# Graph layer and routed feed-forward on one core: degree sums over paired adjacency chunks, with passes moved between engines

### What is the reference?

```python
x = x + gnn(layernorm(x), adj)
x = x + ffn(layernorm(x))

def gnn(x, adj):
    norm = (adj.sum(-1) + 1e-6) ** -0.5
    f_hom = (adj @ ((x @ theta) * norm)) * norm
    f_het = x @ W_h
    gate = sigmoid(x @ W_t + b_t)
    return elu(gate * f_hom + (1 - gate) * f_het)

def ffn(x):   # top 2 of 8 experts for each token, hidden width 512
    scores, idx = top_k(x @ Wg.T + bg, 2)
    p = softmax(scores)
    return sum(p[e] * (relu(x @ W1[e].T + b1[e]) @ W2[e].T + b2[e]) for e in idx)
```

### Which lines change?

VectorE adds chunks 0 and 1, and chunks 2 and 3, of each adjacency from the third batch on; the two sums lie in `w2_sb`, which is therefore loaded after the last degrees. TensorE's degree sums take chunks 4 to 7 first and then the two pair sums. POOL adds the gate's bias, except for the first batch. ScalarE scales `f_hom` (except for the first batch) and copies the degree rows. `choose_experts` comes ahead of the residual on VectorE, and `gate`, `turned_evac` and the third projection change places in their queues.

```diff
...
     QN = N // QT
+    PAIRS = 2
     GP = P // QT
...
         w2_sb = sb("w2_sb", [P, NE * H])
+        pair_sum = w2_sb[:, 0:PAIRS * N].rearrange("p (s n) -> p s n", s=PAIRS)
         ident = sb("ident", [P, P])
...
         deg_summed = sem("deg_summed")
+        pairs_added = sem("pairs_added")
         adj_0_loaded = [[sem(f"adj_0_loaded{q}") for q in range(QT)], adj_loaded[0]]
...
             step(1, 1)
-            sp.dma_start(w2_sb[:, :], w2_t).then_inc(s_wexp, 16)
             sp.dma_start(b2_sb[:, :], b2).then_inc(s_bias, 16)
...
             step(B - 3, 1, nxt3=False)
-            step(B - 2, 0, nxt2=False, nxt3=False)
+            keep(B - 3, 1)
+            sp.wait_ge(deg_rows_summed, B - 1)
+            sp.dma_start(w2_sb[:, :], w2_t).then_inc(s_wexp, 16)
+            copy_rows(B - 3, 1)
...
+            def gate_bias(b, par):
+                pool.wait_ge(proj_read, T * (b + 1))
+                held()
+                g = proj_sb[:, par, :, 2 * D:GN]
+                pool.tensor_tensor(g, g, b_gate_sb[:, :].rearrange("p (o d) -> p o d", o=1).broadcast_to((P, T, D)),
+                                   ALU.add).then_inc(gate_biased, 1)
+            pool.wait_ge(s_const, 32)
+            pool.wait_ge(gate_biased, 1)
+            gate_bias(1, 1)
+            gate_bias(2, 0)
             scatter(0, 0, 0, range(K * T))
...
             with pool.Fori(1, B // 2 - 1) as i:
+                gate_bias(2 * i + 1, 1)
                 scatter(2 * i - 1, 1, i - 1, range(K * T))
+                gate_bias(2 * i + 2, 0)
                 scatter(2 * i, 0, i, range(K * T))
+            gate_bias(B - 1, 1)
             scatter(B - 3, 1, B // 2 - 2, range(K * T))
...
                     pe.wait_ge(slots_ready, b - 2)
-                for c in range(T):
-                    if c % 2 == 0:
+                paired = 0 if isinstance(b, int) and b < 2 else PAIRS
+                parts = [c for c in range(T) if c >= 2 * paired] + [-1 - n for n in range(paired)]
+                for c in parts:
+                    if c < 0:
+                        pe.wait_ge(pairs_added, PAIRS * (b - 2) - c)
+                    if c >= 0 and c % 2 == 0:
                         pe.wait_ge(adj_loaded[par][c // 2], 16 * (r + 1))
+                    of = adj_sb[:, par, c * N:(c + 1) * N] if c >= 0 else pair_sum[:, -1 - c, :]
                     for j in range(QT):
-                        at = c * N + j * QN
-                        m = pe.matmul(deg_rows_ps[j * GP:(j + 1) * GP, :], ones_f[:, 0:GP], adj_sb[:, par, at:at + QN],
-                                      start=(c == 0), stop=(c == T - 1), skip_group_check=True)
+                        m = pe.matmul(deg_rows_ps[j * GP:(j + 1) * GP, :], ones_f[:, 0:GP], of[:, j * QN:(j + 1) * QN],
+                                      start=(c == 2 * paired), stop=(c == (-paired if paired else T - 1)),
+                                      skip_group_check=True)
                 m.then_inc(deg_rows_summed, 1)
...
                 degree_rows(b + 1, 1 - par, r + par)
+                projected_next(2)
                 turn_x1(b - 1, 1 - par, range(1, 2))
-                projected_next(2)
                 if not late:
...
         def _(act):
+            def degree_rows_evac(b):
+                act.wait_ge(deg_rows_summed, b)
+                act.activation(deg_rows[:, :], deg_rows_ps, ACT.Copy).then_inc(deg_rows_ready, 1)
             def turned_evac(b, ps=turn_ps, halves=range(2)):
...
                                    scale=roots[:, par, VAR_X, t:t + 1]).then_inc(proj_read, 1)
+            def scale_f_hom(b, par, h):
+                act.wait_ge(proj_read, T * b + (h + 1) * HALF)
+                act.wait_ge(roots_ready, b + 2)
+                if h == 1:
+                    act.wait_ge(f_hom_ready, 2 * b + 1)
+                for j in range(HALF):
+                    t = h * HALF + j
+                    m = act.activation(proj_sb[:, par, t, 0:D], proj_sb[:, par, t, 0:D], ACT.Copy,
+                                       scale=roots[:, 1 - par, DEG, t:t + 1])
+                m.then_inc(f_hom_ready, 1)
...
                 hom_evac(b - 1, 1 - par, r - 1 + par, 1)
+                scale_f_hom(b, par, 1)
                 elu_exp(b - 1, 1 - par, 1)
...
                 hom_evac(0, 0, 0, 0)
+                degree_rows_evac(1)
                 elu_exp(0, 0, 0)
...
                 hom_evac(b - 1, 1 - par, r - 1 + par, 1)
-                gate(b, par)
+                scale_f_hom(b, par, 1)
                 evac_next(0)
                 elu_exp(b - 1, 1 - par, 1)
+                gate(b, par)
                 evac_next(1)
-                turned_evac(b - 1)
+                turned_evac(b - 1, halves=range(0, 1))
+                degree_rows_evac(b + 1)
+                turned_evac(b - 1, halves=range(1, 2))
                 evac_next(2)
...
                 evac_next(5)
+                scale_f_hom(b + 1, 1 - par, 0)
                 second_norm(b - 1, 1 - par, r - 1 + par, range(HALF, T))
...
                 dve.wait_ge(x_stats_ready, b + 1)
-            def degree_rows(b):
-                dve.wait_ge(deg_rows_summed, b)
-                dve.tensor_copy(deg_rows[:, :], deg_rows_ps).then_inc(deg_rows_ready, 1)
...
+            def add_pair(b, par, r, n):
+                dve.wait_ge(adj_loaded[par][n], 16 * (r + 1))
+                dve.sem_inc(dve_waits, 1)
+                dve.tensor_tensor(pair_sum[:, n, :], adj_sb[:, par, 2 * n * N:(2 * n + 1) * N],
+                                  adj_sb[:, par, (2 * n + 1) * N:(2 * n + 2) * N], ALU.add).then_inc(pairs_added, 1)
             def gate_bias(b, par):
...
                 table(1, 0, FULL)
-                gate_bias(b, par)
                 residual(b - 1, 1 - par, 1)
...
                 combine(0, 0, 0)
-                degree_rows(1)
                 inverse_roots(0, 0, range(DEG, VAR_X1))
...
                 residual(0, 0, 0)
-                scale_f_hom(1, 1, 1)
                 row_stats(0, 0, range(0, HALF))
...
-                gate_bias(b, par)
+                add_pair(b + 1, 1 - par, r + par, 0)
                 combine(b - 1, 1 - par, 1)
+                add_pair(b + 1, 1 - par, r + par, 1)
                 first_table(range(0, 2))
...
                     x_stats(b + 2, par, r + 1)
-                degree_rows(b + 1)
                 first_table(range(3, 4))
                 inverse_roots(b, par, range(DEG, VAR_X1 + 1))
-                scale_f_hom(b + 1, 1 - par, 0)
                 combine(b, par, 0)
                 top_two(b - 1, 1 - par)
+                choose_experts(b - 1)
                 residual(b, par, 0)
                 first_table(range(4, 6))
-                choose(b - 1, 1 - par, r - 1 + par)
-                scale_f_hom(b + 1, 1 - par, 1)
+                choose_ids(b - 1, 1 - par, r - 1 + par)
                 row_stats(b, par, range(0, HALF))
...
```

### What did one profiled run look like?

One profiled execution on the slowest core, in us unless ns is written; L12 is line 12 of the kernel. 1 busy time (PEld: TensorE's weight loads), 2 busy tenths in 40 slices (PEclk: granted clock), 3 DMA queues, 4 the chain that ended last, 5 costly groups with the idle time before them and its releaser, 6 DMA issues.

```text
span 492.3 us, 15168 instructions
## 1 busy us (share of the span) xinstructions
PE 474.8 (96%) x4239; PEld 433.3 (88%) x4240; DVE 343.7 (70%) x1543; ACT 266.7 (54%) x807; POOL 266.2 (54%) x294
## 2 busy tenths in 40 slices
PE   8999999999999999999999999999999999999990
PEld 6788687878797878999999999999999999999990
DVE  3558797979797988987676765545545456777785
ACT  3243564647474747466575555555556565655550
POOL 3000007575756657577777777777454545445451
PEclk9999999999999999999999999999999999999995
DMA  7998399998878672397868887877777789899996
GB/s 260 352 404 328 132 329 349 381 354 298 290 275 287 237 272 65 107 305 200 262 188 243 245 226 220 238 240 233 213 206 201 224 283 301 270 290 323 334 325 226
DMA packets 72527, 129.43 MB, mean 263 GB/s; under 512 B 10544, under 2 KB 38960, under 8 KB 68768
## 3 DMA queue, kind: packets, MB, share of 16 engines
q1 hardware_dynamic: 60400, 106.11, 67.5%
q0 software_dynamic: 8416, 17.38, 9.7%
q10 hardware_dynamic: 3664, 5.37, 3.0%
HBM read 97.87 MB, written 22.56 MB: 245 GB/s over the span
## 4 chain that ended last, share of the span: by engine, by line
PE 85%; DVE 7%; issue 3%; DMA 2%; POOL 1%; ACT 1%; SPq 0%; DVEq 0%; POOLq 0%; ACTq 0%
PE bank L880 24%; PE bank L866 24%; PE bank L682 17%; PE bank L669 8%; PE bank L648 4%; PE bank L856 3%; PE bank L596 1%; POOL expert_out L567 1%; DMA x_t_sb<-in_x_t 1%; DMA expert_out<-adj_sb 1%; PE bank L740 1%; DVE stats L1175 1%; DMA adj_sb<-expert_out 1%; PE bank L604 1%; DVE z_sb L1299 1%
## 5 line engine op out<-in xcount | busy, mean ns | idle before, releaser
L545 POOL DMA_INDIRECT routed<-payload,slot x128 | 131.2, 1025 | 127.7 <-DVE slot L1382 77.2
L567 POOL DMA_INDIRECT expert_out<-adj_sb x135 | 130.7, 968 | 87.9 <-ACT adj_sb L1003 61.3
L866 PE MATMUL bank<-w_sb,adj_sb 128*128 x1080 | 143.6, 276 | 0.2
L880 PE MATMUL bank<-adj_sb 128*128 128x128 f32 x1080 | 142.7, 275 | 0.0
L866 PEld LDWEIGHTS bank<-w_sb,adj_sb 128*128 128x128 f32 x1080 | 131.3, 192 | 1.4 <-issue 0.6
L880 PEld LDWEIGHTS bank<-adj_sb 128*128 128x128 f32 x1080 | 131.4, 192 | 0.0
L682 PEld LDWEIGHTS bank<-proj_sb,adj_sb 128*128 128x128 f32 x960 | 115.7, 192 | 14.6 <-issue 2.7
L682 PE MATMUL bank<-proj_sb,adj_sb 128*128 128x128 f32 x960 | 119.2, 276 | 0.2 <-DVE proj_sb L1246 0.2
L1601 DVE TENSOR_SCALAR adj_sb<-bank,adj_sb 128x128 f32<-128x128 f32 x270 | 82.2, 346 | 51.6 <-PE bank L880 47.6
L1003 ACT ACTIVATE adj_sb<-adj_sb 128x128 f32<-128x128 f32 x135 | 54.2, 402 | 109.0 <-DVE adj_sb L1590 108.0
L1009 ACT ACTIVATE adj_sb<-bank,adj_sb 128x128 f32<-128x128 f32 x270 | 82.0, 353 | 0.2 <-PE bank L880 0.2
(11 more groups left out here) (154 smaller groups left out, 385.3 us busy)
## 6 DMA issues: line engine op xcount, KB each, us to landing
adj_sb<-in_w1b_t SPq DMA_DIRECT2D x135, 258.0 KB
adj_sb<-in_adj_t SPq DMA_DIRECT2D x28, 1024.0 KB, 6.7
adj_sb<-routed SPq DMA_DIRECT2D x135, 65.0 KB
adj_sb<-expert_out SPq DMA_DIRECT2D x14, 512.0 KB, 5.2
x<-in_x SPq DMA_DIRECT2D x8, 512.0 KB, 6.4
x_t_sb<-in_x_t SPq DMA_DIRECT2D x8, 512.0 KB, 5.4
adj_sb<-in_adj_t SPq DMA_DIRECT2D x8, 512.0 KB, 8.4
x<-z_sb SPq DMA_DIRECT2D x8, 512.0 KB, 4.0
```

Of the source, the lines that this page charges most:

```text
L545: pool.indirect_dma_start(routed[:, :], bass.IndirectOffsetOnAxis(ap=slot[:, par, k, t:t + 1], axis=0), payload[:, par, k, t, :], None).th ...
L567: pool.indirect_dma_start(expert_out[:, :], bass.IndirectOffsetOnAxis(ap=dest[:, s:s + 1], axis=0), y_out[:, s, :], None).then_inc(returne ...
L866: m = pe.matmul(bank[6 + (c + 1) % 2][:, 0:D], h_t[:, (c + 1) % 2, j * P:(j + 1) * P], w2_sb[:, cols(col + j * D, D)], start=(j == 0), sto ...
L880: m = pe.matmul(bank[2 * (c % 2) + half][:, j * P:(j + 1) * P], w1[:, (c + 1) % R, n * P:(n + 1) * P], rt_t[:, (c + 1) % 2, :], start=True ...
```

### How long did it take before?

| | before |
|---|---|
| median of 3 | 494.53 us |
| profiled execution, own time | 494.15 us |
| its span in the profile | 492.3 us |
| TensorE (PE) busy | 474.8 us, 96% |
| TensorE weight loads (PEld) busy | 433.3 us, 88% |
| VectorE (DVE) busy | 343.7 us, 70% |
| ScalarE (ACT) busy | 266.7 us, 54% |
| GpSimd (POOL) busy | 266.2 us, 54% |
| DMA, mean over the span | 263 GB/s |

### What did the forecast say?

The prediction took TensorE to bound the first stage: 494.5 us, less 5.5 for the pair sums, plus 0.5 for waiting on the adjacency's last quarter, gives 489.5 us, with 487.8 to 492.8 us in 8 of 10 cases.

### Faster or slower?

Run time stayed within half a per cent, up by 0.48%.

The changed kernel takes 497.03 us (median of 12, 495.27 to 497.74) beside 494.99 us (median of 12) for the kernel before: a ratio of 1.0048, 95% interval 1.0035 to 1.0061. It is slower by 2.0 us, where 489.5 us was forecast.

The account below looks back on a forecast made before the run.

Parts of the forecast that it names:

- the price of the gate's bias on POOL: POOL in the first stage: one pass of perhaps 2 us a batch, ahead of a scatter that still waits for its slots.
- The room on VectorE and POOL: First stage, 105 to 135 us: VectorE busy 25.02 and POOL 19.72 of 30.00 us, so they have room for what moves.
- a third idle: POOL in the first stage, busy 19.72 of 30.00 us, was taken to have room for one more pass a batch.
- The term of the pair sums: TensorE's degree sums, first stage: two chunks fewer save 0.92 us a batch, 5.5 us over batches 2 to 7.
- The 0.5 us for the adjacency's last quarter: TensorE's degree sums: about 0.5 us lost because the adjacency's last quarter is wanted four chunks, 1.8 us, earlier.
- The route to a slower kernel: First stage: VectorE's queue stands on an unlanded adjacency quarter, TensorE waits over 1.5 us in six steps; ScalarE adds as much.
- my likeliest case: Whole kernel: 489.5 us; faster by over 0.5% had chance 0.83.
- within 0.5%: Whole kernel: time within 0.5% of the kernel before, chance 0.12.
- slower: Whole kernel: slower than the kernel before, chance 0.05.
- The second stage: The part after the first stage: keeps its work and starts 5.5 us sooner.

### Why was the prediction wrong?

**The main cause.** The step that failed is the price of the gate's bias on POOL, which was taken to cost POOL's time only, "one pass of perhaps 2 us a batch". It takes 2.36 us there, which is near, but while it ran, VectorE finished no instruction with both operands in SBUF in any of these traces. One over 128x128 elements (`place_k`, which turns the experts chosen into slots for the routed rows) went from 0.28 to as much as 2.71 us. VectorE fell behind, TensorE waited 4.3 us for its residuals, and everything that the pair sums had gained in the first stage was lost; the 2 us beyond that came in the second stage (below). With the pass left out (and with it the bias of seven batches) and all else of the change kept, the kernel took 489.13 us beside 495.67; with the bias back on VectorE, 490.42 us beside 495.67; with memsets that occupy POOL as long in the pass's place, 489.86 us beside 494.72. The Trainium skill, page "SBUF — State Buffer", section "Who interferes with whom", states this: a VectorE instruction with two SBUF inputs contends with a GpSimd instruction that reads SBUF, and not with one that only writes it. By that section the traces agree on both halves: 2.70 us beside the reading pass, 0.28 us beside the memsets.

**The room on VectorE and POOL.** I compared busy shares and read 5 us of 30 as free on VectorE. In one step of the kernel before (108.57 to 134.16 us, 25.59 us) VectorE was busy for 21.61 us; of the 4.0 us left, half is small gaps between one instruction and the next and short pauses for its own results. What it waited for other engines was 2.0 us, in two places of its timeline:

```profile
108.57 0.17 DVE L1212 TENSOR_SCALAR under_root<-bank 128x8 f32<-128x8 f32 x1 [0.67 <-PE bank L657]
...
127.64 0.69 DVE L1299 SCALAR_TENSOR_TENSOR z_sb<-z_sb,neg_sb 128x512 f32<-128x512 f32 x1 [1.36 <-ACT neg_sb L974]
```

From these 2.0 us the change takes 0.9 by making TensorE's step shorter and gives back 0.6 by the passes it moves; 1.7 us are left, and the hold-up of up to 2.4 us does not fit. With the bias back on VectorE (1.2 us) it just fits, and there TensorE waited for a residual only twice, 1.3 us in all. In the changed kernel the second wait had shrunk to 0.23 us: VectorE had nothing left to give. This sum gives the sign and a part of the size: by it a step would be 0.7 us too long, while the step at 119 us was 1.3 us longer than with the bias on VectorE.

POOL was taken for "a third idle", and it was less than that. Its 16 scatters of a batch with the short gaps between them took 21.0 us of a step in the kernel before (98.25 to 119.21 us), which leaves 4.6 us, and not a third of the step. In the changed kernel this room is gone:

```profile
123.48 1.22 POOL L552 DMA_INDIRECT routed<-payload,slot  x1 [1.50 <-issue]
...
144.72 0.97 POOL L552 DMA_INDIRECT routed<-payload,slot  x1 [0.30 <-issue]
145.71 2.36 POOL L567 TENSOR_TENSOR proj_sb<-proj_sb,b_gate_sb 128x1024 f32<-128x1024 f32 x1
```

In this round the pass takes 2.4 us (the one at 119.62 us), the wait for the slots that come from `place_k` 1.5 us, the scatters 22.2 us: 26.1 us, the whole step. With the memsets in the pass's place the same sum is 2.8 + 0.9 + 21.1 = 24.8 us, no more than TensorE's step.

**It fed on itself.** The length of the stretched instruction over successive batches of the changed kernel was 0.68, 1.70, 2.70, 2.71, 2.24 and 2.06 us. The first time the pass began 1.8 us ahead of it (67.48 and 69.30 us), most of the pass fell on instructions that are not held up, and 0.4 us were lost. From the third on the two began within 0.5 us of each other, and nearly all of the pass was lost. By the timelines POOL and VectorE closed a circle: the pass holds `place_k`, `place_k` releases the scatters, and the next pass stands behind the scatters. No run changed the scatters alone, so this circle is read and not shown. Without the pair sums the scatters took 20.9 us, POOL had 0.55 to 0.90 us left to wait for ScalarE before the pass, and the stretched instruction stayed at 0.67 to 0.69 us in five steps running; in the sixth the pass met an instruction over 8 columns, which took 2.31 us in place of 0.17, and TensorE waited 2.21 us. In this order of work the pass was bearable as long as the adds were not there: the change without pair sums was even with the kernel before (495.58 beside 495.67 us). In the order of the kernel before it was not: moved to POOL alone, the bias made that kernel take 501.28 us beside 495.67.

**The term of the pair sums was right.** Forecast were 0.92 us a batch, 5.5 us in all. Measured steps are 24.77 us with the sums and 25.64 us without (with the pass left out, and with the pair sums undone), 0.87 us a batch and 5.2 us for six. The kernel without the pass took 489.13 us, where 489.5 us was forecast for the whole change; that these agree so well is partly luck, for in its profiled execution the first stage ended 6.7 us earlier than before and the second took 1.4 us longer. The adds cost 1.22 us each, as taken from the bias pass.

**The 0.5 us for the adjacency's last quarter** were more than it cost: in the changed kernel the degree sums waited once, 0.70 us for the weights and 0.22 us for the matmuls behind them, at 151.45 us, and with the pass left out once, 0.37 us for the weights.

**The route to a slower kernel** that I named, VectorE standing on an adjacency quarter that has not landed, did not happen: the adds had 0.2 us of idle time before them in eight instances. Its time, about 499 us, was nearer to the measured one than my likeliest case, by another cause. The measured ratio of 1.0048 lies just inside the band "within 0.5%", which I had given 0.12, and at the edge of "slower", which I had given 0.05.

**The second stage, and what stays open.** It was forecast to take as long as before. In the profiled executions the changed kernel's first stage ends 0.1 us later than before and its second takes 276.9 us where it took 274.8 (span less the start of the stage's third transpose). So the hold-up accounts for the gain that was lost, and the 2.0 us by which the kernel became slower lie in the second stage. More than half of them come without the pass, and without the pair sums, too: counted in the same way, the second stage takes 276.3 us with the bias on VectorE, 276.3 with the pass left out, 276.0 with the memsets and 276.1 with the pair sums undone, and 275.1 with nothing but the bias moved to POOL. In the changed kernel's trace TensorE's weight load stood once for 1.08 us, at 402.49 us, on routed rows whose load had queued behind the wait for returned results; with the pass left out it stood 0.51 us at that place. Which of the other moves lengthens the second stage, and whether the last 0.6 to 0.9 us belong to the pass or to chance, was not tested; each of these figures is of one execution.

### What carries over to other kernels?

Before elementwise work goes to POOL, look at what VectorE does in that window: if it has an instruction with both operands in SBUF, its time counts on VectorE as well, in the changed kernel up to 2.4 us for a 2.36 us pass. Take an engine's room from the waits in its timeline, not from its busy share: here VectorE was not busy for 4.0 us of a step, and 2.0 us of that were room. And when a change has several parts, price the one that nobody seems to pay for: the rest of this change was worth 6.5 us, and all of it was lost with a pass that saved VectorE 1.2 us.

### What did the hardware show that I had not expected?

A VectorE instruction over 8 columns (0.17 us) took 2.17 to 2.92 us and one over 128 columns up to 2.71 us beside the same kind of POOL pass: the length follows from when POOL ends, for those that were held ended 0.03 to 0.16 us after the pass. VectorE's statistics, and its adds with one operand in PSUM, ran unhindered in the same window. The order of the two records does not tell who waits: `place_k` is recorded from 119.45 us, 0.17 us ahead of POOL's pass, and still ended after it, and an instruction over 8 columns was recorded 0.52 us ahead of one (197.92 and 198.44 us) and ended 0.04 us after it. And not only reads count: beside POOL memsets VectorE's two-operand instructions kept their lengths, but a conversion from float32 to int32 over 16 columns took 0.39 to 0.69 us in place of 0.17 in five of six batches.
